# Attention plus ternary FFN on eight cores: keys and queries projected head by head, and four more pairs of FFN blocks by seven products

**Trace summary.** The page is one execution under the profiler, slowest core; times in us unless marked ns, Lnnn a source line. Parts: engine busy times, 40 slices in busy tenths (PEclk is TensorE's granted clock), DMA queues, the critical chain, the costliest instruction groups (busy, mean ns, idle before and its releaser), DMA issues.

```text
span 2566.6 us, 37509 instructions; the slowest of 8 cores (2551.4 to 2566.6 us)
## 1 busy us (share of the span) xinstructions
PE 2489.2 (97%) x13344; PEld 1234.1 (48%) x13344; DVE 1258.5 (49%) x2081; ACT 1105.2 (43%) x1032; POOL 387.1 (15%) x484
## 2 busy tenths in 40 slices
PE   5987999999999999899999999999999999999999
PEld 3544455455555555455555444444444444444444
DVE  3454266566666666566666233666766760101011
ACT  4665333333333333457777202544544553323241
POOL 0000000000000000000000002455455450000000
PEclk9998999999999999999999999999999999999999
DMA  9732856737565556955565677556556659767481
GB/s 223 209 114 95 177 104 127 109 74 137 110 119 84 126 116 138 176 116 106 102 117 90 142 143 153 83 88 117 109 102 118 109 101 230 177 138 167 84 174 48
DMA packets 254293, 323.92 MB, mean 126 GB/s; under 512 B 146592, under 2 KB 188064, under 8 KB 250912
## 3 DMA queue, kind: packets, MB, share of 16 engines
q0 software_dynamic: 42752, 163.60, 36.5%
q10 hardware_dynamic: 138624, 58.74, 13.1%
q1 hardware_dynamic: 72736, 99.18, 12.7%
HBM read 358.68 MB, written 63.44 MB: 164 GB/s over the span
## 4 chain that ended last, share of the span: by engine, by line
PE 82%; DMA 6%; DVE 4%; ACT 3%; issue 3%; ACTq 0%; DVEq 0%; POOL 0%; POOLq 0%; SPq 0%
PE sc L557 13%; PE pa L398 11%; PE sc L624 11%; PE pa L394 8%; PE pa L557 5%; PE pa L624 4%; PE pav L473 4%; PE sc L421 4%; DMA AR<-AR 3%; PE pa L494 3%; PE sc L533 3%; PE sc L398 3%; PE pav L557 3%; PE pa L511 3%; PE pav L428 2%
## 5 line engine op out<-in xcount | busy, mean ns | idle before, releaser
L1066 ACT ACTIVATE AR<-AR 128x2048 f16<-128x2048 bf16 (+1 forms) x192 | 360.0, 1906 | 288.2 <-DMA AR<-wd 199.8
L398 PE MATMUL pa<-AR 128*128 128x512 bf16 x1536 | 357.2, 379 | 0.0
L557 PE MATMUL sc<-AR 128*128 128x512 f16 x1552 | 341.3, 379 | 0.0
L749 DVE CUSTOM_DVE_ANT_0 sc<-sc,MASK 128x1920 f32<-128x1920 f32 x128 | 276.9, 2163 | 111.7 <-PE sc L421 108.7
L1050 ACT COPY AR<-pav 128x1024 bf16<-128x1024 bf16 x95 | 96.2, 1012 | 493.5 <-PE pav L428 493.5
L624 PE MATMUL sc<-AR 128*128 128x512 bf16 x1280 | 286.5, 379 | 0.0
L1041 ACT ACTIVATE AR<-sc,smx 128x2176 bf16<-128x2176 f32 x128 | 266.0, 2078 | 26.1 <-DMA AR<-AR 19.2
L394 PE MATMUL pa<-AR 128*128 128x512 bf16 x1152 | 270.8, 382 | 0.0
L557 PEld LDWEIGHTS sc<-AR 128*128 128x128 f16 x1552 | 152.0, 98 | 183.0
L930 DVE TENSOR_TENSOR AR<-AR,SIL 128x512 f32<-128x512 f32 x32 | 22.0, 687 | 396.8 <-ACT SIL L1142 396.8
L398 PEld LDWEIGHTS pa<-AR 128*128 128x128 bf16 x1536 | 142.3, 98 | 149.4
(11 more groups left out here) (121 smaller groups left out, 2875.8 us busy)
## 6 DMA issues: line engine op xcount, KB each, us to landing
AR<-wg POOLq DMA_DIRECT2D x64, 512.0 KB, 5.7
AR<-wu POOLq DMA_DIRECT2D x64, 512.0 KB, 6.6
AR<-wd POOLq DMA_DIRECT2D x64, 512.0 KB, 7.1
AR<-x_tm ACTq DMA_DIRECT2D x16, 1024.0 KB, 7.0
d_v<-AR SPq DMA_DIRECT2D x24, 512.0 KB, 4.3
d_k<-AR SPq DMA_DIRECT2D x24, 512.0 KB, 7.6
AR<-d_k POOLq DMA_DIRECT2D x16, 768.0 KB, 8.6
AR<-d_v POOLq DMA_DIRECT2D x16, 768.0 KB, 6.6
```

What stands on the lines that cost most here:

```text
L398: mm = e.matmul(bank, AR[:, w0:w0 + 128], tokens(0, b if kind == "k" else 4 + b, k), start=(k == 0), stop=(k == DC - 1))
L557: mm = e.matmul(BANK[m % 8], f16(w0 + k * 128, 128), a[:, k], start=(k == 0), stop=(k == 7))
L749: chain(e.tensor_tensor_reduce(SC[:, 128:2048], SC[:, 128:2048], MASK[:, 128 * t + 128:128 * t + 2048], -SCALE, 3e38, ALU.add, ALU.min, sm ...
L1066: e.sign(out, AR[:, w0:w0 + 2048]).then_inc(s_sign, 1)
```

**Starting point.**

| what | before |
|---|---|
| time, median of 3 runs (lowest to highest) | 2630.51 us (2568.44 to 2886.39) |
| the profiled execution's own time | 2568.36 us |
| its span, slowest core | 2566.6 us |
| spans of the eight cores | 2551.4 to 2566.6 us |
| granted TensorE clock, mean of a core | 0.992 to 0.994 |
| TensorE busy | 2489.2 us (97%) |
| VectorE busy | 1258.5 us (49%) |
| ScalarE busy | 1105.2 us (43%) |
| GpSimd busy | 387.1 us (15%) |
| moved by DMA | 323.92 MB, mean 126 GB/s |

**Reference program.**

```python
# x: (2, 4096, 2048) f32; Wq, Wk, Wv, Wo: (2048, 2048); W_g, W_u: (8192, 2048); W_d: (2048, 8192)
def attn(x, Wq, Wk, Wv, Wo):            # 16 heads of 128, window of 2048 keys
    q, k, v = x @ Wq, x @ Wk, x @ Wv    # per head
    scores = einsum('bqhd,bkhd->bhqk', q, k)
    scores = where((diff < 0) | (diff >= 2048), -inf, scores)
    a = softmax(scores / sqrt(128))
    return einsum('bhqk,bkhd->bqhd', a, v) @ Wo

def ffn(x, W_g, W_u, W_d):
    xq = activation_quant(rms_norm(x))  # round to -128..127, then back by the row's scale
    g = silu(xq @ sign(W_g).T)
    u = xq @ sign(W_u).T
    return (g * u) @ sign(W_d).T

xn = layernorm(x)
return x + attn(xn) * silu(ffn(xn))
```

**Change tried.** The plain stage keeps 12 FFN blocks, and 26 pairs (22 before) go by seven products. Attention tiles come every 24 matmuls in place of 28 beside the projections, so that 112 tiles (14 heads) fit there and 16 (2 heads) stay beside the gate stage. Keys and queries of heads 4 to 15 are projected head by head, 8 units each, with values by groups of four heads between them, and their weights are loaded by head into four slots. A block of four spilled units may now hold two heads or keys and queries, and is then stored in runs. The loads of the quantized tokens and the first FFN weights wait for later units.

```diff
-OP = 20
+OP = 12
 NP = (FC - OP) // 2
...
-for _g in (1, 2, 3):
-    BLOCKS += [("k", _g, b) for b in range(6)] + [("q", _g, b) for b in range(2)] + [("v", _g, b) for b in range(6)]
-NUNIT = 4 * len(BLOCKS)
+def head_units(h):
+
+    return [("k", h, b) for b in range(6)] + [("q", h, b) for b in range(2)]
+
+
+def value_units(g):
+
+    return [("v", g, tt) for tt in range(CT)]
...
+UNITS += head_units(4) + head_units(5) + value_units(1) + head_units(6) + head_units(7) + value_units(2)
+UNITS += head_units(8) + head_units(9) + head_units(10) + head_units(11) + head_units(12) + value_units(3)
+UNITS += head_units(13) + head_units(14)[0:4] + head_units(14)[4:6] + head_units(15)[0:2]
+UNITS += head_units(14)[6:8] + head_units(15)[6:8] + head_units(15)[2:6]
+NUNIT = len(UNITS)
...
+def head_slot(kind, h):
+
+    return 2 * (h % 2) + "kq".index(kind)
+
+
+def slot_free(kind, h):
+
+    return 48 if h < 6 else projected(kind, h - 2)
...
+SLOT = 24
+NJ = 112
+NG = NQT - NJ
...
-    for j in range(96):
-        at[4 + 28 * j] = ("s", j)
-        if j < 95:
-            at[4 + 28 * j + 27] = ("d", j)
+    for j in range(NJ):
+        at[4 + SLOT * j] = ("s", j)
+        if j < NJ - 1:
+            at[4 + SLOT * j + SLOT - 1] = ("d", j)
             for part in range(NPART):
-                at[4 + 28 * (j + 1) + 18 - 8 * (NPART - 1 - part)] = ("t", j, part)
-    for p in range(47):
-        at[4 + 28 * (2 * p + 3) + 23] = ("av", p)
+                at[4 + SLOT * (j + 1) + 16 - 8 * (NPART - 1 - part)] = ("t", j, part)
+    for p in range(NJ // 2 - 1):
+        at[4 + SLOT * (2 * p + 3) + 19] = ("av", p)
...
-        j = 96 + n
-        if 2 <= n <= 34 and n % 2 == 0:
-            steps += [("g", n, 0, 4), ("av", (n + 92) // 2), ("g", n, 4, 8)]
+        j = NJ + n
+        if 2 <= n <= NG + 2 and n % 2 == 0:
+            steps += [("g", n, 0, 4), ("av", (j - 4) // 2), ("g", n, 4, 8)]
...
+                for kind, h, tb, i, n in spill_runs(b):
+                    e.dma_start(out={"k": d_k, "q": d_q}[kind][h, :, tb * 512:(tb + n) * 512],
+                                in_=half[:, i * 512:(i + n) * 512]).then_inc(s_evst[b % 2], 16)
...
-                    if 208 <= u < 216:
-
-                        i = u - 208
+                    if 216 <= u < 220:
+
                         e.wait_ge(s_pg, u)
-                        e.dma_start(out=AR[:, xn_col(i):xn_col(i) + 2048], in_=d_xq[i]).then_inc(s_xqt, 16)
+                        for i in (2 * (u - 216), 2 * (u - 216) + 1):
+                            e.dma_start(out=AR[:, xn_col(i):xn_col(i) + 2048], in_=d_xq[i]).then_inc(s_xqt, 16)
...
-                    e.wait_ge(s_pg, (200, 203, 206, 209, 212, 214, 216, 218)[n])
+                    e.wait_ge(s_pg, (203, 211, 214, 217, 221, 222, 223, 224)[n])
...
+            load_head("k", 14, 8)
+            load_head("q", 14, 9)
+            load_keys(12)
+            load_values(12)
+            load_weights(0)
+            load_head("k", 15)
+            load_head("q", 15)
+            load_keys(13)
+            load_values(13)
+            load_weights(1)
+            load_weights(2)
+            load_values(14)
+            load_weights(3)
+            load_keys(14)
             for n in range(4, 8):
                 load_weights(n)
-            load_values(12)
-            load_keys(13)
-            load_values(13)
+            load_keys(15)
             for n in range(8, NS + 8):
                 load_weights(n)
-                if n == 16:
-                    load_keys(14)
...
+                if n == 11:
                     load_values(15)
```

More of the change, by code:

```diff
@@ L71, in s3_col @@
 def s3_col(qt):      return 8192 + qt * 1024
-BLOCKS = [(kind, 0, b) for b in range(4) for kind in "vk"]
-BLOCKS += [("v", 0, 4), ("k", 0, 4), ("q", 0, 0), ("k", 0, 5), ("q", 0, 1), ("v", 0, 5)]
-for _g in (1, 2, 3):
-    BLOCKS += [("k", _g, b) for b in range(6)] + [("q", _g, b) for b in range(2)] + [("v", _g, b) for b in range(6)]
-NUNIT = 4 * len(BLOCKS)
+def head_units(h):
+    return [("k", h, b) for b in range(6)] + [("q", h, b) for b in range(2)]
+def value_units(g):
+    return [("v", g, tt) for tt in range(CT)]
+FIRST = [(kind, b) for b in range(4) for kind in "vk"]
+FIRST += [("v", 4), ("k", 4), ("q", 0), ("k", 5), ("q", 1), ("v", 5)]
+UNITS = [(kind, 0, 4 * b + s) if kind == "v" else (kind, s, b) for kind, b in FIRST for s in range(4)]
+UNITS += head_units(4) + head_units(5) + value_units(1) + head_units(6) + head_units(7) + value_units(2)
[3 more added lines that the diff above has]
+NUNIT = len(UNITS)
 UNIT0 = 56
@@ L87, with projected, spill_runs, stored_through @@
 ORDER0 += range(36, UNIT0)
[L89 to L94, removed]
+def projected(kind, h):
+    return 1 + max(u for u in range(NUNIT) if UNITS[u][:2] == (kind, h))
+def head_slot(kind, h):
+    return 2 * (h % 2) + "kq".index(kind)
+def slot_free(kind, h):
+    return 48 if h < 6 else projected(kind, h - 2)
+def spill_runs(b):
+    if b < UNIT0 // 4 or UNITS[4 * b][0] == "v":
+        return []
+    runs = []
+    for i in range(4):
+        kind, h, tb = UNITS[4 * b + i]
+        if runs and runs[-1][:2] == [kind, h]:
+            runs[-1][4] += 1
+        else:
+            runs.append([kind, h, tb, i, 1])
+    return runs
+def stored_through(b):
+    return 16 * sum(max(1, len(spill_runs(c))) for c in range(b % 2, b + 1, 2))
+def last_block(kinds, h, parity):
+    blocks = [u // 4 for u in range(NUNIT) if UNITS[u][0] in kinds and UNITS[u][1] == h and u // 4 % 2 == parity]
+    return max(blocks)
 OT0 = 16
@@ L162, in beside_gate @@
     for n in range(2 * OP):
-        j = 96 + n
-        if 2 <= n <= 34 and n % 2 == 0:
-            steps += [("g", n, 0, 4), ("av", (n + 92) // 2), ("g", n, 4, 8)]
+        j = NJ + n
+        if 2 <= n <= NG + 2 and n % 2 == 0:
+            steps += [("g", n, 0, 4), ("av", (j - 4) // 2), ("g", n, 4, 8)]
         else:
             steps.append(("g", n, 0, 8))
-        if n < 32:
+        if n < NG:
             steps.append(("s", j))
         steps.append(("g", n, 8, 16))
-        if n <= 32:
+        if n <= NG:
             for part, (k0, k1) in enumerate([(0, 12), (12, 16)][2 - NPART:]):
@@ L294, in build_program @@
         s_mask = sem("s_mask")
-        s_w = {WA: sem("s_wa"), WB: sem("s_wb"), WX: sem("s_wx")}
+        s_wh = [sem(f"s_wh{i}") for i in range(4)]
+        s_wb = sem("s_wb")
+        s_wx = sem("s_wx")
         s_id = sem("s_id")
@@ L369, in project @@
             def project(u, k0, k1, m=0):
-                kind, g, b = BLOCKS[u // 4]
-                sub = u % 4
-                base, n = QUARTER[kind, g]
+                kind, h, b = UNITS[u]
                 bank = BANK[m % 4] if u < UNIT0 else BANK[6 + u % 2]
-                if k0 == 0:
[L376 to L379, removed]
+                if kind == "v":
+                    base = WB
+                elif u < UNIT0:
+                    base = (WA if kind == "k" else WX) + h * 2048
+                else:
+                    base = WA + head_slot(kind, h) * 2048
+                if k0 == 0:
+                    if kind == "v":
+                        e.wait_ge(s_wb, 64 * (h + 1))
+                    elif u >= UNIT0:
+                        e.wait_ge(s_wh[head_slot(kind, h)], 16 * (h // 2 - 1))
+                    elif kind == "k":
+                        e.wait_ge(s_wk0[h], 16)
                     else:
-                        e.wait_ge(s_w[base], 64 * (n if base == WA else n + 1))
+                        e.wait_ge(s_wx, 64)
                     if 4 <= m and u < UNIT0:
@@ L391, in project @@
                         w0 = base + k * 512
-                        tt = 4 * b + sub
-                        x0 = xn_col(tt) + k * 128
+                        x0 = xn_col(b) + k * 128
                         mm = e.matmul(bank, AR[:, x0:x0 + 128], AR[:, w0:w0 + 512],
@@ L396, in project @@
                     else:
-                        w0 = base + sub * 2048 + k * 128
+                        w0 = base + k * 128
                         mm = e.matmul(bank, AR[:, w0:w0 + 128],
@@ L584, in _ @@
                     u = ORDER0[i]
-                    kind, _, b = BLOCKS[u // 4]
+                    kind, _, b = UNITS[u]
                     if kind == "v":
-                        e.wait_ge(s_tne, 2 * (4 * b + u % 4 + 1))
+                        e.wait_ge(s_tne, 2 * (b + 1))
                     elif u % 4 == 0:
@@ L725, in evict @@
                 if u % 4 == 0:
-                    e.wait_ge(s_evst[b % 2], 16 * (b // 2))
+                    e.wait_ge(s_evst[b % 2], stored_through(b - 2))
                 e.wait_ge(s_pg, u + 1)
-                if BLOCKS[b][0] == "v":
+                if UNITS[u][0] == "v":
                     dst = half.rearrange("p (h t n) -> p h t n", h=4, t=4)[:, :, u % 4, :]
@@ L790, in sums_of_tokens @@
                     e.wait_ge(s_cxst[r], 16 * 16)
-                    e.wait_ge(s_evst[r], 16 * 28)
```

(121 more changed lines are left out.)

**Effect.** New time over old: 1.0149, so slower.

| | before | after |
|---|---|---|
| time, median of 4 runs (lowest to highest) | 2602.45 us (2568.44 to 2886.39) | 2608.76 us (2602.19 to 2620.18) |
| ratio after to before, 95% interval | | 1.0149 (1.0111 to 1.0187) |
| the profiled execution's own time | 2568.36 us | 2620.18 us |
| mean span of the eight cores | 2559.0 us | 2582.2 us |
| slowest core above that mean | 7.6 us | 36.4 us |

The account below looks back on a forecast made before the run. TensorE, busy 97% of the 2566.6 us span, was taken to bound the kernel. Sum: 2568.4 - 13.8 (matmuls) - 5.9 (tiles) + 5 (slots) + 3 (stage change) = 2556.7 us; predicted 2557 us, range 2539 to 2583 us.

Parts of the forecast that it names:

- 64 matmuls fewer, 13.8 us: On TensorE's own path: four more pairs by seven products save 64 matmuls, sixteen taking 3.45 us, so 13.8 us go.
- Sixteen tiles beside the projections and not beside gate, 5.9 us: Two tiles' attention costs 5.45 us beside gate, 4.71 beside projections; sixteen moved tiles save about 0.37 us each, 5.9 us.
- Tighter slots, 5 us back: Slots of 24 matmuls, not 28: scores-to-exponential chain nearly meets the 6.60 us short slot; 0.1 us lost in 56 slots.
- The change of stage, 3 us: Weights, tokens and last heads' keys still arrive together, closer to use; 3 us more beside an existing 6.3 us TensorE wait.
- The strongest way to slower: Head 13's keys queue behind two weight loads, short slots wait half a microsecond: 28 us plus 10 us of loads, about 2587.

Follow-up runs that it names:

- the last one's: Changed kernel with the 4 KB store at unit 140 and seven of eight quantized-token loads left out; ratio to the kernel before 1.0041 (1.0008 to 1.0074).

**Why the prediction was wrong.**

The forecast was 2557 us, 2539 to 2583, half a per cent faster; the kernel became 1.5% slower (ratio 1.0149, 1.0111 to 1.0187), and all four executions took 2602 us or more. A change within 2% came true, the direction and the range did not. The main cause is transfers that the new order brings together. They hold up the transposes by DMA, with them ScalarE and TensorE, whose granted clock then falls to its lower level: TensorE waited 57.8 us for them on the slowest core, and some 11 us before. Issuing one 4 KB store 20 units earlier and leaving out seven of the eight loads of quantized tokens left a ratio of 1.0041 (1.0008 to 1.0074), and two cores without long waits then took 2541.8 and 2545.8 us. The remaining 0.4% is in part waits that these two edits do not remove.

**64 matmuls fewer, 13.8 us: held.** Four pairs more took 96.7 us (628.5 from 531.8), 24.2 us each, which is 112 matmuls at 0.216 us; the 8 blocks left the gate stage, which fell from 360.4 to 209.5 us with the tiles that left it too.

**Sixteen tiles beside the projections and not beside gate, 5.9 us: about right on the gate side.** By its steps the gate stage should have fallen by 154 us (16 steps at 6.9 us of matmuls and 2.7 us of attention); it fell by 150.9. What the tiles cost beside the projections is the next term.

**Tighter slots, 5 us back: right direction, wrong wait, a third of the size.** The chain of scores, maximum and exponential was to miss the shorter slot by 0.1 us. Two slots would then take 15.16 us. This is a quiet stretch of TensorE's timeline after (core 1; L485 is the transposes, L451 projections, L530 the product with the values, L478 the scores):

```profile
655.94 0.22 PE L485 MATMUL pav<-IDN,AR 128*128 128x128 bf16 x1
655.99 0.81 PE L451 MATMUL pa<-AR 128*128 128x512 bf16 x3
656.85 1.91 PE L530 MATMUL pav<-AR 128*128 128x256 bf16 x16
...
659.78 1.08 PE L478 MATMUL sc<-AR 128*128 128x512 bf16 x5
...
666.45 1.08 PE L478 MATMUL sc<-AR 128*128 128x512 bf16 x5
...
672.17 1.91 PE L530 MATMUL pav<-AR 128*128 128x256 bf16 x16
```

Two slots take 15.32 us (656.85 to 672.17), 0.26 us over the 15.06 us of the work, so 56 pairs of slots would lose 15 us and not 5 if all are like this one. The wait is not where it was feared: the short slot takes 6.67 us (659.78 to 666.45) against 6.60 without any wait. It is before the product with the values. VectorE, same core:

```profile
656.26 0.23 DVE L819 COPY AR<-pav 128x128 bf16<-128x128 bf16 x1 [0.45 <-PE pav L485]
```

Only 3 matmuls (0.65 us) lie between the last transposed block and that product, and 0.91 us pass (655.94 to 656.85); the product waits for VectorE's copy of that block out of its bank, which ends at 656.49 us. The kernel before has 5 matmuls there. This reading is of the trace; no run put the two matmuls back.

**The change of stage, 3 us: the step that failed.** That weights, tokens and keys would arrive together was seen, and priced at half of one wait of the kernel before (6.3 us). They cost 3.8 to 29.7 us of waits by core, and on the slowest core some 7 us of work more, because the clock was at its lower level for half of 75 us. The small price fits data spread over a stage. But it is a burst: 4 MB of tokens in 4 units, with transposes that took 23.1 us on the slowest core. With seven of the eight token loads left out they took 6.3 us on that core, and the waits there were 0 to 6.7 us (0 to 10.6 us where the store was moved as well).

**A term that was missing: the 4 KB store.** The diff does not touch it. What changed is what runs beside it. In the old schedule it landed in 11.5 to 18.1 us, with no wait over 2 us beside it; beside weight loads it took 37.7 us on one core, with transposes at 23.1 us, loads at over 31 us and 25.5 us of waits. Moved away in the new kernel it left at most 4.5 us there on seven cores of eight, and 8.0 us on the eighth; moved by 8 units into loads in the old kernel it gave that one waits of 6 to 16 us on six cores and a ratio of 1.0059 (1.0025 to 1.0093). The Trainium skill, page "DMA: Bandwidth & Descriptors", section "Specifications", puts the least size of a transfer at line rate at 512 bytes and says that smaller ones are done as read-modify-write. The slow landing agrees: 4 KB in pieces of 4 bytes took 11.5 us at the least, a load of 512 KB 5.8 us. That the store holds up other queues is what the runs here show.

**The slowest of eight.** The sum was worked out on one core. A wait of up to 30 us that strikes cores unequally counts at its worst core: the mean span grew by 23.2 us, the slowest by 52.0.

**The strongest way to slower** was to be head 13's keys, projected four units before their scores, and half a microsecond in each short slot, about 2587 us. The measured time lies beyond even that, and this mechanism did not occur: no core waited for keys or queries after 300 us, and the short slots wait 0.07 us.

Without collisions the change would be worth less than forecast, if anything. With the store moved and the seven token loads left out, core 0 against the fastest core before took 47.3 us more beside the projections (860.8 from 813.5), 151.5 less beside gate and 96.7 more in the pairs, 7.5 us less in all; but that core before had 5 us of waits itself, and in the executions beside this run the kernel before had a core at 2541.3 us, as fast as this one's 2541.8.

**What stays open:** which transfer holds up the transposes near 320 us (8 to 17 us on some cores, not always the same ones, and at most 2.8 us with slots of 28, where six cores ran at 0.82 of the clock). The value weights' loads seem to take part: with them issued later no core waited near 320 us, but six waited near 380 us. Open too is why some cores escape a collision that strikes others with the same program.

**What to carry to other kernels.**

When an order of work is changed, list the transfers that keep their place in the program and look at what now runs beside them, small ones first: what a store of 4-byte pieces costs depends on its neighbours. A transpose by DMA inside a tight chain makes the chain as slow as the worst moment of the queues, so price bursts at its slowest landing (21.85 us stood in the trace before), not at the usual 5 us. On several cores take the worst core's waits, and add the work that the low clock costs around each.

**What the runs showed of the hardware.**

- A store of 1024 pieces of 4 bytes slowed other queues, on the core that it struck most: transposes from 4.7 to 23.1 us, a load of 512 KB from 7.5 to 31.3 us.
- The issue of a DMA transpose, 1.23 us in a quiet stretch, blocked ScalarE for 16.62 and 21.21 us beside the store and the loads.
- The granted clock was at neither of its two levels in some stretches of some runs, with TensorE busy throughout. Core 5 with the new order and slots of 28:

```profile
250.00:410.00 160.00, 160.00 (x746) 0.82 0.58 124
410.00:570.00 160.00, 158.56 (x961) 1.00 0.54 104
```

Six cores of that run show it, and two to six cores in each of the other experiments' profiled executions but the last one's, always between some 180 and 415 us; no core of the kernel before or of the changed kernel in the executions shown first. At 0.82 for 160 us a core loses 29 us of work. The edits do not seem to bring it: in the executions of the kernel before that ran beside the experiments, many cores have a mean clock of 0.982 to 0.985 and not 0.993, which is the size that such a stretch would give. What sets it off stays open.
